# First loads and first rounding of a graph convolution kernel: x by unit, first k tiles in transfers of their own

## The edit

The host lays x out as `[unit, partition, k, branch, D]`, so that x of a unit is one transfer, with one stretch of 2 KB in each partition in place of two of 1 KB in two transfers; `x_raw`, `x_hi` and `x_lo` follow this order. The first k tile of x gets a transfer on ScalarE's queue; the first k tile of adjacency of units 0 and 1 gets one on SyncE's, that of unit 0 ahead of all others. The first k tile of x is rounded by VectorE, the first of adjacency half by ScalarE, half by VectorE. TensorE has 7 long and 3 short warm-up matmuls, and a routine of its own for unit 0, which can use k tile 0 before k tile 1 is there.

```diff
-    WARM_UP = 9
+    WARM_UP = 7
+    WARM_UP_SHORT = 3
...
-    x_units = [x.rearrange("(p k) d -> p k d", p=P) for x in (x1, x2)]
...
-        x_raw = sb("x_raw", [P, XRING, BRANCHES, KU, D])
-        x_hi = sb("x_hi", [P, BRANCHES, KT, D], F32R)
-        x_lo = sb("x_lo", [P, BRANCHES, KT, D], F32R)
+        x_raw = sb("x_raw", [P, XRING, KU, BRANCHES, D])
+        x_hi = sb("x_hi", [P, KT, BRANCHES, D], F32R)
+        x_lo = sb("x_lo", [P, KT, BRANCHES, D], F32R)
...
@@ sync
-                if first(c) and u == 0:
-                    sp.dma_start(adj_raw[:, 0, 0:C], adj_tiles[0, 0, :, 0, :]).then_inc(adj_first_loaded, 16)
-                    sp.dma_start(adj_raw[:, 0, C:], adj_tiles[0, 0, :, 1:, :].rearrange("p k i -> p (k i)")
-                                 ).then_inc(adj_loaded[0], 16)
+                if first(c) and u < 2:
+                    sp.dma_start(adj_raw[:, u, C:], adj_tiles[0, u, :, 1:, :].rearrange("p k i -> p (k i)")
+                                 ).then_inc(adj_loaded[u], 16)
                     return
...
-                for b in range(BRANCHES):
-                    sp.dma_start(x_raw[:, u % XRING, b], x_units[b][:, u * KU:(u + 1) * KU, :]
-                                 ).then_inc(x_loaded[u % XRING], 16)
-
+                k = 1 if u == 0 else 0
+                sp.dma_start(x_raw[:, u % XRING, k:], x_units[u, :, k:]).then_inc(x_loaded[u % XRING], 16)
+
+            def load_k0(u):
+                sp.dma_start(adj_raw[:, u, 0:C], adj_tiles[0, u, :, 0, :]).then_inc(adj_k0_loaded[u], 16)
+
+            load_k0(0)
             for u in range(UNITS):
                 load_x(u)
+                if u == 1:
+                    load_k0(1)
                 load_unit(0, u)
...
@@ scalar
+            def split_k0(u, at):
+                act.wait_ge(adj_k0_loaded[u], 16)
+                nc.scalar.activation(adj_hi[:, u, at], adj_raw[:, u, at], ACT.Copy).then_inc(adj_k0_hi[u], 1)
+
...
+                        if u == 0:
+                            split_k0(0, LEFT)
                         split_x(u)
+                        if u == 1:
+                            split_k0(1, WHOLE)
...
+            act.dma_start(x_raw[:, 0, 0], x_units[0, :, 0]).then_inc(x_first_loaded, 16)
             act.wait_ge(ln_eps_ready, 1)
...
@@ vector
+            def split_first_k():
+
+                dve.wait_ge(x_first_loaded, 16)
+                nc.vector.tensor_copy(x_hi[:, 0], x_raw[:, 0, 0]).then_inc(x_first_hi, 1)
+                dve.wait_ge(adj_k0_loaded[0], 16)
+                nc.vector.tensor_copy(adj_hi[:, 0, RIGHT], adj_raw[:, 0, RIGHT]).then_inc(adj_first_hi_right, 1)
+                dve.wait_ge(x_first_hi, 1)
+                nc.vector.tensor_tensor(x_lo[:, 0], x_raw[:, 0, 0], x_hi[:, 0].bitcast(F32), ALU.subtract
+                                        ).then_inc(x_first_lo, 1)
...
@@ tensor
+            def first_unit():
+
+                for k in range(KU):
+                    if k == 0:
+                        pe.wait_ge(x_first_hi, 1)
+                        pe.wait_ge(adj_k0_hi[0], 1)
+                        pe.wait_ge(adj_first_hi_right, 1)
+                    else:
+                        pe.wait_ge(x_hi_ready, 1)
+                        pe.wait_ge(adj_hi_ready, 1)
+                    for b in range(BRANCHES):
+                        kt, xh, xl, ah, al = operands(b, 0, k, WHOLE)
+                        nc.tensor.matmul(agg[b][:, :], xh, ah, start=k == 0, stop=False)
+                    pe.wait_ge(*((x_first_lo, 1) if k == 0 else (x_lo_ready, 1)))
+                    for b in range(BRANCHES):
+                        kt, xh, xl, ah, al = operands(b, 0, k, WHOLE)
+                        nc.tensor.matmul(agg[b][:, :], xl, ah, start=False, stop=False)
+                for k in range(KU):
+                    pe.wait_ge(*((adj_first_lo, 1) if k == 0 else (adj_lo_ready, 1)))
+                    for b in range(BRANCHES):
+                        kt, xh, xl, ah, al = operands(b, 0, k, WHOLE)
+                        nc.tensor.matmul(agg[b][:, :], xh, al, start=False, stop=False)
+
             def unit_by_parts(u):
 
                 pe.wait_ge(x_hi_ready, u + 1)
                 for k in range(KU):
-                    pe.wait_ge(*((adj_first_hi, 1) if u == 0 and k == 0 else (adj_hi_ready, u + 1)))
+                    pe.wait_ge(*((adj_k0_hi[1], 1) if u == 1 and k == 0 else (adj_hi_ready, u + 1)))
...
             for _ in range(WARM_UP):
                 nc.tensor.matmul(agg[BR1_RIGHT][:, :], warm[:, 0:P], warm[:, :], start=True, stop=True)
-            for u in range(0, UNITS - GU):
+            for _ in range(WARM_UP_SHORT):
+                nc.tensor.matmul(agg[BR1_RIGHT][:, 0:P], warm[:, 0:P], warm[:, 0:P], start=True, stop=True)
+            first_unit()
+            for u in range(1, UNITS - GU):
...
+    x_units = np.stack([np.asarray(x), np.asarray(L0_gnn_x2)]).reshape(2, P, units, KU, D).transpose(2, 1, 3, 0, 4)
```

More of the change, by code:

```diff
@@ L14, with gnn_resnorm_kernel @@
 LN_EPS = 1e-5
-def gnn_resnorm_kernel(nc: bass.Bass, adj_tiles, x1, x2, eps, w_in_out, bias_cols, bias_rows_2, bm, out):
+def gnn_resnorm_kernel(nc: bass.Bass, adj_tiles, x_units, x1, eps, w_in_out, bias_cols, bias_rows_2, bm, out):
     CHUNKS, UNITS, _, KU, C = adj_tiles.shape
@@ L104, in gnn_resnorm_kernel @@
         adj_loaded = sems("adj_loaded", RING)
-        adj_first_loaded = sem("adj_first_loaded")
-        adj_first_hi = sem("adj_first_hi")
+        adj_k0_loaded = sems("adj_k0_loaded", 2)
+        adj_k0_hi = sems("adj_k0_hi", 2)
+        adj_first_hi_right = sem("adj_first_hi_right")
+        adj_first_lo = sem("adj_first_lo")
+        x_first_loaded = sem("x_first_loaded")
+        x_first_hi = sem("x_first_hi")
+        x_first_lo = sem("x_first_lo")
         adj_hi_ready = sem("adj_hi_ready")
@@ L238, in split_x @@
             def split_x(u):
-                act.wait_ge(x_loaded[u % XRING], 16 * BRANCHES * (u // XRING + 1))
-                nc.scalar.activation(x_hi[:, :, u * KU:(u + 1) * KU, :], x_raw[:, u % XRING], ACT.Copy
+                k = 1 if u == 0 else 0
+                act.wait_ge(x_loaded[u % XRING], 16 * (u // XRING + 1))
+                nc.scalar.activation(x_hi[:, u * KU + k:(u + 1) * KU], x_raw[:, u % XRING, k:], ACT.Copy
                                      ).then_inc(x_hi_ready, 1)
+            def split_k0(u, at):
+                act.wait_ge(adj_k0_loaded[u], 16)
+                nc.scalar.activation(adj_hi[:, u, at], adj_raw[:, u, at], ACT.Copy).then_inc(adj_k0_hi[u], 1)
             def split_unit(c, u):
[L244 to L248, removed]
+                start = C if first(c) and u < 2 else 0
                 act.wait_ge(adj_loaded[u % RING], c * (16 * UNITS // RING) + 16 * (u // RING + 1))
@@ L339, in _ @@
         def _(dve):
+            def split_first_k():
[6 more added lines that the diff above has]
+                                        ).then_inc(x_first_lo, 1)
             def split_x(u):
+                k = 1 if u == 0 else 0
                 dve.wait_ge(x_hi_ready, u + 1)
-                at = slice(u * KU, (u + 1) * KU)
-                nc.vector.tensor_tensor(x_lo[:, :, at, :], x_raw[:, u % XRING], x_hi[:, :, at, :].bitcast(F32),
+                at = slice(u * KU + k, (u + 1) * KU)
+                nc.vector.tensor_tensor(x_lo[:, at], x_raw[:, u % XRING, k:], x_hi[:, at].bitcast(F32),
                                         ALU.subtract).then_inc(x_lo_ready, 1)
@@ L347, in split_group @@
                 for u in range(g * GU, (g + 1) * GU):
+                    start = 0
                     if first(c):
                         split_x(u)
+                        if u == 0:
+                            dve.wait_ge(adj_k0_hi[0], 1)
+                            dve.wait_ge(adj_first_hi_right, 1)
+                            nc.vector.tensor_tensor(adj_lo[:, 0, 0:C], adj_raw[:, 0, 0:C],
+                                                    adj_hi[:, 0, 0:C].bitcast(F32), ALU.subtract
+                                                    ).then_inc(adj_first_lo, 1)
+                            start = C
                     dve.wait_ge(adj_hi_ready, c * UNITS + (u + 1))
-                    nc.vector.tensor_tensor(adj_lo[:, u % RING, :], adj_raw[:, u % RING, :],
-                                            adj_hi[:, u % RING, :].bitcast(F32), ALU.subtract
+                    nc.vector.tensor_tensor(adj_lo[:, u % RING, start:], adj_raw[:, u % RING, start:],
+                                            adj_hi[:, u % RING, start:].bitcast(F32), ALU.subtract
                                             ).then_inc(adj_lo_ready, 1)
@@ L436, in _ @@
             nc.vector.memset(ones[:, :].bitcast(F32), 1.0).then_inc(ones_ready, 1)
+            split_first_k()
             for g in range(GROUPS):
@@ L484, in operands @@
                 cols = slice(k * C + at.start, k * C + at.stop)
-                return (kt, x_hi[:, b, kt, :], x_lo[:, b, kt, :],
```

(8 more changed lines are left out.)

## What the kernel has to compute

```python
def _cxin_conv(x, a, eps, W, b):
    ax = a @ x
    h = ax + (1.0 + eps[0]) * ax
    for i in range(L):
        h = jax.nn.relu(h @ W[i].T + b[i])
    return h
out1 = _cxin_conv(x1, G1, eps1, W1, b1)
out2 = _cxin_conv(x2, G2, eps2, W2, b2)
merged = jnp.concatenate((out1, out2), axis=1)
...
x = _layernorm(x + (merged @ Wm.T + bm), axis=-1)   # G1 and G2 are both adj
```

## Baseline

| | |
|---|---|
| median of three runs | 417.46 us |
| profiled execution: its own time / its span | 417.19 / 415.6 us |
| TensorE (PE) busy | 405.7 us, 98% of the span |
| VectorE (DVE) busy | 244.3 us, 59% |
| ScalarE (ACT) busy | 208.2 us, 50% |
| share of PE in the chain that ended last | 96% |
| mean granted TensorE clock | 0.996 |
| 1st to 5th slice (10.4 us each), PE busy in tenths | 7, 9, 9, 9, 9 |
| 1st to 5th slice, moved by DMA | 237, 385, 391, 387, 341 GB/s |

### One profiled run, no edit

The page is one execution under the profiler, slowest core; times in us unless marked ns, Lnnn a source line. Parts: engine busy times, 40 slices in busy tenths (PEclk is TensorE's granted clock), DMA queues, the critical chain, the costliest instruction groups (busy, mean ns, idle before and its releaser), DMA issues.

```text
span 415.6 us, 5550 instructions
## 1 busy us (share of the span) xinstructions
PE 405.7 (98%) x1936; PEld 338.8 (82%) x1936; DVE 244.3 (59%) x339; ACT 208.2 (50%) x274; POOL 20.8 (5%) x29
## 2 busy tenths in 40 slices
PE   7999999999999999999999999999999999999993
PEld 3888888888888888888888888888888888888992
DVE  3877774952759345691567806586184943559134
ACT  4766585623575146740677207572266524573161
POOL 1000100010000100010000200001000010002000
PEclk9999999999999999999999999999999999999998
DMA  7999875580747507394265824558055670810000
GB/s 237 385 391 387 341 262 170 193 297 0 234 171 240 214 28 264 115 307 144 86 217 167 293 95 149 188 205 278 37 205 194 217 241 2 261 43 27 25 2 26
DMA packets 25292, 76.27 MB, mean 183 GB/s; under 512 B 3200, under 2 KB 7680, under 8 KB 25280
## 3 DMA queue, kind: packets, MB, share of 16 engines
q1 hardware_dynamic: 24048, 72.17, 50.4%
q0 software_dynamic: 1232, 3.93, 2.6%
HBM read 74.00 MB, written 2.10 MB: 183 GB/s over the span
## 4 chain that ended last, share of the span: by engine, by line
PE 96%; DMA 1%; DVE 1%; SPq 1%; ACT 0%; issue 0%
PE agg L492 25%; PE agg L494 25%; PE agg L493 25%; PE agg L504 3%; PE agg L514 3%; PE agg L509 3%; PE layer L541 3%; PE layer L538 3%; PE layer L539 3%; PE merged L553 2%; DMA adj_raw<-adj_tiles 1%; PE merged L555 1%; SPq L184 0%; ACT adj_hi L250 0%; DVE stats L397 0%
## 5 line engine op out<-in xcount | busy, mean ns | idle before, releaser
L492 PE MATMUL agg<-adj_hi,x_hi 128*128 128x512 f32 (+1 forms) x488 | 183.6, 376 | 0.0
L494 PE MATMUL agg<-adj_hi,x_lo 128*128 128x512 f32 (+1 forms) x488 | 183.3, 376 | 0.0
L493 PE MATMUL agg<-adj_lo,x_hi 128*128 128x512 f32 (+1 forms) x488 | 183.2, 375 | 0.0
L352 DVE TENSOR_TENSOR adj_lo<-adj_raw,adj_hi 128x1024 fp32r<-128x1024 f32 x128 | 150.7, 1223 | 17.2 <-ACT adj_hi L250 16.2
L250 ACT ACTIVATE adj_hi<-adj_raw 128x1024 fp32r<-128x1024 f32 (+1 forms) x128 | 127.3, 1058 | 12.8 <-DMA adj_raw<-adj_tiles 9.6
L492 PEld LDWEIGHTS agg<-adj_hi,x_hi 128*128 128x128 f32 x488 | 91.8, 188 | 17.2 <-issue 0.3
L493 PEld LDWEIGHTS agg<-adj_lo,x_hi 128*128 128x128 f32 x488 | 91.8, 188 | 16.9
L494 PEld LDWEIGHTS agg<-adj_hi,x_lo 128*128 128x128 f32 x488 | 91.8, 188 | 16.6
L367 DVE TENSOR_TENSOR h_lo<-h,h_hi 128x512 fp32r<-128x512 f32 (+1 forms) x48 | 32.4, 676 | 60.1 <-ACT h L281 60.1
L359 DVE SCALAR_TENSOR_TENSOR h_lo<-agg,scale,h_hi 128x512 fp32r<-128x512 f32 (+1 forms) x17 | 12.2, 719 | 77.9 <-ACT h_hi L273 77.9
L279 ACT ACTIVATE h_hi<-layer,bias 128x512 fp32r<-128x512 f32 (+1 forms) x46 | 31.3, 680 | 52.5 <-PE layer L541 52.4
(11 more groups left out here) (77 smaller groups left out, 201.6 us busy)
## 6 DMA issues: line engine op xcount, KB each, us to landing
adj_raw<-adj_tiles SPq DMA_DIRECT2D x127, 512.0 KB, 4.5
x_raw<-x SPq DMA_DIRECT2D x32, 128.0 KB, 5.2
resid<-x POOLq DMA_DIRECT2D x8, 256.0 KB, 5.0
out<-normed POOLq DMA_DIRECT2D x7, 256.0 KB, 2.4
adj_raw<-adj_tiles SPq DMA_DIRECT2D x2, 256.0 KB, 3.0
w_raw<-w_in_out SPq DMA_DIRECT2D x1, 512.0 KB, 8.7
out<-normed SPq DMA_DIRECT2D x2, 128.0 KB, 2.2
bm_rows<-bm SPq DMA_DIRECT2D x1, 64.0 KB, 7.6
```

The costliest lines, as they stand in the source:

```text
L352: nc.vector.tensor_tensor(adj_lo[:, u % RING, :], adj_raw[:, u % RING, :], adj_hi[:, u % RING, :].bitcast(F32), ALU.subtract).then_inc(adj ...
L492: nc.tensor.matmul(agg[s][:, at], xh, ah, start=kt == 0, stop=False)
L493: nc.tensor.matmul(agg[s][:, at], xh, al, start=False, stop=False)
L494: mm = nc.tensor.matmul(agg[s][:, at], xl, ah, start=False, stop=kt == KT - 1)
```

## Measured

The kernel needs nearly the same time, 0.49% less.

Seven runs of the changed kernel have a median of 415.30 us (415.10 to 416.45), beside 417.85 us (416.46 to 418.95) for seven of the kernel before. The ratio is 0.9951, with a 95% interval of 0.9933 to 0.9969: the change takes away 1.3 to 2.8 us.

The account below looks back on a forecast made before the run. TensorE's unbroken matmuls in chunk 0 were taken to bound the kernel; unit 2 starting at 11.4 in place of 13.20 us gives 1.8 us, and 417.46 less 1.8 is 415.7 us, range 414.8 to 416.7.

Parts of the forecast that it names:

- The size: Whole kernel: 1.8 us off 417.46, so 415.7 us; faster by more than 0.5% 0.33, within 0.5% 0.64, slower 0.03.
- What bounds the place: Chunk 0: TensorE never waits from about 10.4 us; only drawing that run forward counts, ahead of it a 1.42 us wait.
- The start: Ahead of unit 0: warm-up ends at about 4.9 us, first adjacency tile ready by then, unit 0 about 0.75 us earlier.
- The landings: Units 1 and 2 land 1.2 to 1.5 us earlier; TensorE starts unit 2 at about 11.4 us, not 13.20.
- The wider pieces: Early loads: 2 KB pieces and half as many x transfers bring 292 GB/s (5 to 10 us) nearer to 385.
- The rest keeps its length: From unit 2 on, each unit lands faster than its 2.7 us of matmuls, so the remaining time is unchanged.
- The way to no gain: Early loads: held by bytes alone, unit 2 rounded at 11.67 us as before, earlier start only a longer wait; 417.4 us.

## Review

### Why the prediction was right on the size, and where its steps missed

The main cause of the outcome: the loads and roundings of the first units set when TensorE's unbroken run of matmuls begins, and the change drew that run forward. TensorE's first matmul of unit 2 came at 11.70 us where it had come at 13.20, and everything behind it, to the last normalization at 410.29 us where it had been 411.82, kept the 1.5 us. The larger part is the transfer and the rounding of their own for the first k tile of unit 1: with unit 1 loaded and rounded whole in an otherwise changed kernel, TensorE began unit 1 at 9.76 in place of 8.70 us and unit 2 at 12.57 us, 0.87 us later. The layout of x gives the rest: with the kernel before and the layout alone, unit 2 began at 12.56 us, 0.64 us earlier than before. With x in two narrower transfers in an otherwise changed kernel it began at 12.10 us, 0.40 us later, since the adjacency of unit 2 was rounded from 10.90 in place of 10.49 us. The two parts need each other: either the end of unit 1 or the rounding of unit 2 can hold unit 2 back. In the changed kernel they are level: unit 1 would have let TensorE go on at 11.65 us, and the rounding ended at 11.55, 0.15 us before TensorE started.

**The size.** The sum was 415.7 us, from 417.46 less 1.8; measured were 415.30 and 417.85 us. In part that is luck. The traces show 1.5 us where 1.8 were forecast; the measured medians differ by 2.55 us and the spans by 2.0 us, of which 0.47 us lie behind the last normalization, in the last store, a part that the change leaves alone and in which six kernels with the same tail differed by 0.35 us among themselves. What makes the medians differ by 1 us more than the head does is not shown.

**What bounds the place.** It was said that only the run from unit 2 on counts, and that the wait ahead of unit 1 must shrink by an earlier landing. That held: the wait went from 1.42 to 0.36 us.

**The start.** It was put at about 4.9 us and 0.75 us won. TensorE began at 5.15 us, since VectorE's half of the rounding ended only at 5.01 us, and unit 0 ended near 8.3 in place of 7.6 us: its parts came with pauses between. None of this was on the path. With unit 1 whole, the early start changed unit 2 by 0.01 us against the kernel that had only the layout. The 0.75 us are a gain only as far as the data of unit 1 follow.

**The landings.** They were estimated 1.2 to 1.5 us earlier, and unit 2 to start at 11.4 us, from a landing at 10.3 and 1.06 us of rounding. Its rounding began 1.18 us earlier than before, at 10.49 us (for 11.67), and TensorE started 0.15 us after the end of it, a term that the sum left out; in the kernel before it was there too, 0.14 us at unit 1 (10.40 us, rounding ended at 10.26). These 0.19 and 0.15 us are the difference between 11.4 and the measured 11.70. The start of unit 1 was mis-sized by more, 8.70 us for 7.8: ScalarE takes x of unit 1 first (from 7.23 us), then the first k tile of adjacency (from 7.93 us). Alone it would have held unit 2 until 11.65 us.

**The wider pieces.** The layout was credited with a higher early rate. From 5 to 10 us the rate rose from 292 to 353 GB/s; it was 345 with the layout alone, and 325 and 335 in the two changed kernels with x in two narrower transfers, so part of the rise came without wider pieces. In the unbroken stream from 12 to 30 us the three kernels with two narrow x transfers a unit moved 389 to 391 GB/s, the five with one wide transfer 398 to 403. Number and width of the transfers were always changed together, so which of the two does it is open. The number counts early for another reason too: SyncE took 0.39 to 0.43 us for each of the first issues, and it began to issue the adjacency of unit 2 at 5.23 us in the kernel before and in the changed one with two x transfers, at 4.28 us in the changed kernel and at 3.81 us with the layout alone. The Trainium skill, "DMA: Bandwidth & Descriptors", section Specifications, puts the least transfer for line rate at 512 B. By that, pieces of 1 KB and of 2 KB would move at one rate; these traces show 2 to 4% between the kernels that have them, which may be the number's doing.

**The rest keeps its length.** This step missed a second path. It was said that TensorE never waits behind 10.4 us in chunk 0 and so any gain there is carried to the end. But behind the last load of chunk 0 a chain runs over the low parts of the weights, the small factor `scale` and two units of chunk 1 to `h_lo`, the low part of chunk 0's result, and TensorE may write its first buffer again, for chunk 1, only when `h_lo` is done. In the kernel before that chain took 8.7 us from the last load, `h_lo` ended at 51.17 us, and TensorE took up the buffer at 51.31 us, 0.03 us later than it could have. Wherever TensorE waited for `h_lo` it started 0.14 or 0.15 us after the end of it, so the chain already was the later path there, if by next to nothing. A gain at the head is kept only if the last load comes earlier too. In the profiled execution it did, by 1.65 us (40.84 for 42.49). In near copies of the changed kernel it came later, and TensorE paused 0.58 us (nine warm-up matmuls) and 0.31 us (unit 1 whole); with two x transfers it paused 0.57 us there and 0.09 us somewhat earlier, for the same last load, and with a slower restart behind each pause only 0.23 of the 1.10 us won at unit 2 were left at the first layer matmul. With `scale` computed ahead of the weights' low parts `h_lo` ended 0.96 us ahead of need, and the kernel took 415.39 us, no different from the changed one within its interval. That the gain was kept whole is thus partly luck of when the last load landed. How often executions of the changed kernel itself pause there was not seen; its one trace does not, with 0.16 us to spare.

**The way to no gain.** It was that unit 2 would be rounded at 11.67 us as before, and the earlier start only become a longer wait. Unit 2 was rounded from 10.49 us. The longer wait came where unit 1 was left whole: unit 0 began at 5.15 us, and TensorE waited 1.40 us ahead of unit 1, as long as before the change.

### What to carry to other kernels

Before you credit a gain at the head, look for the next place where another engine's chain meets the one that sets the end, and read its slack: here there was none at 51 us (a pause of 0.03 us), and the list of waits did not show it. Compare the start there with the end of what releases it, and both with a place where the engine is known to wait. Where an engine waits for data early, consider cutting the transfer that it waits for next, and not only the one that it starts with: cutting unit 1 was worth 0.87 us, and the treatment of unit 0 next to nothing without it. What unit 0's treatment adds beside a cut unit 1 was not run. A small producer, such as the 0.15 us of `scale`, is safer ahead of long work on its engine if another engine waits for it: that drew `h_lo` well ahead of need here, though the time of the kernel did not measurably change.

### What the runs showed of the hardware

The last adjacency of chunk 0 was rounded at 40.84, 41.25 and 41.54 us in three kernels with the same loads in the same order, and at 42.23 and 40.65 us in two others, alike among themselves in their loads: 0.7 and 1.6 us of spread over some 13 MB, more than most of the effects studied. One trace of each kernel can't settle effects of half a microsecond there.

Where TensorE had waited, it began 0.14 or 0.15 us after the end of the instruction that released it, whether that was VectorE's (`h_lo` ended at 50.26, 50.81, 50.91 and 51.17 us; TensorE started at 50.41, 50.96, 51.06 and 51.31) or ScalarE's (a rounding ended at 8.56 us; TensorE started at 8.70). Behind each wait for `h_lo` its second matmul then followed after 0.30 or 0.31 us in place of 0.23.

The nine long warm-up matmuls took 4.02 us in the kernel before and 3.44 us in the kernel that differed from the changed one only in having nine. The granted clock reads 1.00 (2.4 GHz) in both, as a mean of the first 42 us. How fast TensorE ran in its first microseconds is thus not read from that column alone.
